# A tokenizer stage without hardware loops, with paired gate products, values made per chunk, two part buffers and one store per part

### Which function is being tuned?

```python
def tok(x, W1, b1, W2, b2, W3, b3):            # x: 4 images, 64 channels, 56 x 56
    t = unfold3x3(x)                           # [b, 3136, 64 channels * 9 taps]
    h1 = relu(t @ W1 + b1)                     # 576 -> 64
    s = sigmoid(h1 @ W2 + b2)                  # 64 -> 576
    return (t * s) @ W3 + b3                   # 576 -> 64

def attn(x, ...):                              # 8 heads of width 8, in float32
    q, k, v = x @ Wq + bq, x @ Wk + bk, x @ Wv + bv
    return softmax(q @ k.T / sqrt(8) + col_bias) @ v @ Wo + bo

h = tok(x, ...)
h = layernorm(h + attn(h, ...))
h = layernorm(h + mixture_of_experts(h, ...))  # 16 experts, the best 2 per token
```

### What does the change do?

The loops over chunks are unrolled. ScalarE writes the output of the first layer twice, on partitions 0 to 63 and on 64 to 127; the second layer's weights stand on both halves too, and the gates of even slots read the lower half, those of odd slots the upper. The gates have four PSUM banks in place of two. The summed chunk is taken out once, not twice. The values are made per chunk, in one bank with the token-major chunk. The buffer of the parts is there twice. The rows of queries and keys lie in DRAM in another order (dimension, then slot), so that one store writes all copies of one part: six stores a chunk in place of twelve. Images load in two pieces. The diff is cut to these points.

```diff
+Q_SLOTS = (slice(0, 3), slice(3, 5), slice(5, 6))
+K_SLOTS = (slice(1, 6, 2), slice(0, 5, 4), slice(2, 3))
+PRODUCTS = 6
+SLOTS = HROWS // HD
+BIAS_SLOT, SHIFT_SLOT = PRODUCTS, PRODUCTS + 1
...
-        self.w2 = keep("tok_w2", [C, NSLOT, P], F32)
+        self.w2 = keep("tok_w2", [P, NSLOT, P], F32)
...
-        h1 = sb("hidden", [C, CH], F32)
+        h1 = sb("hidden", [P, CH], F32)
...
-        hT = sb("h_chunk", [P, CH], F32)
-        hTb = sb("h_image", [P, NP], F32)
-        part = sb("qk_parts_chunk", [P, 3, CH], BF16)
+        h_all = sb("h_image", [P, N], F32)
+        part = [sb(f"qk_parts_chunk{i}", [P, 3, CH], BF16) for i in range(2)]
...
+        BANKS = 4
         p_h1 = bank("p_h1")
-        p_s = [bank("p_s0"), bank("p_s1")]
+        p_s = [bank(f"p_s{i}") for i in range(BANKS)]
         p_h = bank("p_h")
         p_qk = bank("p_qk")
-        p_tm = bank("p_tm")
-        p_v = [bank("p_v0"), bank("p_v1")]
-
...
+                def store(it):
+
+                    b, c = divmod(it, NCH)
+                    sp.dma_start(fill_rows[:, it * FILL:it * FILL + FILL], k.zero[:]).then_inc(filled, 16)
+                    sp.wait_ge(lo_rdy, it + 1)
+                    for i, (d_rows, slots) in enumerate(((k.d_q, Q_SLOTS), (k.d_k, K_SLOTS))):
+                        rows = d_rows[b * H:b * H + H].rearrange("h (d s) n -> (h d) s n", s=SLOTS)
+                        for a, at in enumerate(slots):
+                            copies = len(range(PRODUCTS)[at])
+                            sp.dma_start(rows[:, at, c * CH:c * CH + CH],
+                                         part[it % 2][i * C:i * C + C, a, :].unsqueeze(1).to_broadcast(
+                                             [C, copies, CH])).then_inc(stored[it % 2], 16)
+
+                for it in range(TOTAL):
+                    store(it)
...
                 def gate(it, s):
-                    if s == 0:
-                        pe.wait_ge(h1_rdy, it + 2)
-                    pe.wait_ge(th_rdy, it * NSLOT + max(0, s - 1) + 1)
-                    mm(p_s[s % 2][:, 0:CH], k.w2[:, s, :], h1[:], start=True, stop=True).then_inc(s_sum, 1)
+
+                    half = slice(0, C) if s % 2 == 0 else slice(C, P)
+                    if s < 2:
+                        pe.wait_ge(h1_rdy, 2 * it + 1 + s)
+                    if NSLOT * it + s >= BANKS:
+                        pe.wait_ge(th_rdy, NSLOT * it + s - BANKS + 1)
+                    mm(p_s[(NSLOT * it + s) % BANKS][:, 0:CH], k.w2[half, s, :], h1[half, :],
+                       start=True, stop=True).then_inc(s_sum, 1)
...
+                def queries_keys(it):
+
+                    pe.wait_ge(h_rdy, it + 1)
+                    if it:
+                        pe.wait_ge(r1_rdy, it)
+                    at = it % NCH * CH
+                    mm(p_qk[:, 0:CH], k.wqk[C:P, :], h_all[C:P, at:at + CH], start=True, stop=True).then_inc(qk_sum, 1)
+
+                def tokens_values(it):
+
+                    pe.wait_ge(h_rdy, it + 1)
+                    if it:
+                        pe.wait_ge(v_rdy, value_ops(it - 1))
+                    c = it % NCH
                     for j in range(4):
-                        m = mm(p_tm[0:TM, j * C:j * C + C], hT[C:P, j * TM:j * TM + TM], k.ident[C:P, C:P],
-                               start=True, stop=True)
-                    m.then_inc(tm_sum, 1)
+                        at = c * CH + j * TM
+                        mm(p_tv[0:TM, j * C:j * C + C], h_all[C:P, at:at + TM], k.ident[C:P, C:P], start=True, stop=True)
+                    for j, t in enumerate(new_tiles(c)):
+                        m = min(P, N - t * P)
+                        to = slice((4 + j) * C, (5 + j) * C)
+                        if t == KT - 1:
+                            mm(p_tv[TAIL:P, to], h_all[C:P, t * P:t * P + m], k.wv[C:P, :], start=True, stop=True)
+                        i = mm(p_tv[0:m, to], h_all[C:P, t * P:t * P + m], k.wv[C:P, :], start=True, stop=True)
+                    i.then_inc(tv_sum, 1)
 
                 pe.wait_ge(pad_act, 2)
...
+                for it in range(TOTAL):
+                    if it >= 2:
+                        tokens_values(it - 2)
+                    for s in range(NSLOT):
+                        gate(it, s)
+                    if it:
+                        queries_keys(it - 1)
+                    for s in range(NSLOT):
+                        if it + 1 < TOTAL:
+                            hidden(it + 1, s)
+                        mix(it, s)
+                queries_keys(TOTAL - 1)
+                tokens_values(TOTAL - 2)
+                tokens_values(TOTAL - 1)
...
+                def take_hidden(it):
+                    act.wait_ge(h1_sum, it + 1)
+                    if it:
+                        act.wait_ge(s_sum, it * NSLOT)
+                    for i in range(2):
+                        a(h1[i * C:i * C + C, :], p_h1[0:C, 0:CH], ACT.Relu, bias=k.b1[:]).then_inc(h1_rdy, 1)
+
+                def take_h(it):
+                    act.wait_ge(h_sum, it + 1)
+                    if it >= NCH:
+                        act.wait_ge(tv_sum, it - NCH + 2)
+                    at = it % NCH * CH
+                    a(h_all[C:P, at:at + CH], p_h[C:P, 0:CH], ACT.Identity, bias=k.b3[C:P, :]).then_inc(h_rdy, 1)
...
+                def pad_piece(it):
+
+                    b, c = divmod(it, NCH)
+                    if c == 0:
+                        dve.wait_ge(img_in[0], b * 32 + 64)
+                        dve.wait_ge(h_sum, max(it, 0))
+                    if c == SPLIT_ROWS // 8:
+                        dve.wait_ge(img_in[1], b * 32 + 64)
+                    for dst, at in shifted(b + 1, c * 8, 8):
+                        v.tensor_copy(dst, image[at, c * 8:c * 8 + 8, :]).then_inc(pad_next, 1)
...
+                def middle_part(it):
+                    own = part[it % 2]
+                    dve.wait_ge(hi_rdy, it + 1)
+                    if it:
+                        dve.wait_ge(lo_rdy, it)
+                    v.scalar_tensor_tensor(out=rest[:], in0=p_qk[:, 0:CH], scalar=k.bqk[:], in1=own[:, 0, :],
+                                           op0=ALU.add, op1=ALU.subtract).then_inc(r1_rdy, 1)
+                    if it >= 2:
+                        dve.wait_ge(stored[it % 2], chunk_stores(it - 2))
+                    dve.wait_ge(r1_rdy, it + 1)
+                    v.tensor_copy(own[:, 1, :], rest[:]).then_inc(mid_rdy, 1)
+                    v.tensor_reduce(amax[:, it:it + 1], own[:, 0, :], AX.X, ALU.max,
+                                    apply_absolute_value=True).then_inc(am_rdy, 1)
+
...
+                for it in range(TOTAL):
+                    if it + NCH < TOTAL:
+                        pad_piece(it)
+                    if it >= 2:
+                        take_tokens(it - 2)
+                    for s in range(NSLOT):
+                        gated(it, s)
+                    if it:
+                        middle_part(it - 1)
+                middle_part(TOTAL - 1)
+                take_tokens(TOTAL - 2)
+                take_tokens(TOTAL - 1)
...
```

More of the change, by code:

```diff
@@ L123, in __init__, with slots_of @@
         self.d_w = scratch("expert_weights", [EXP, P, 2 * C + FF], F32)
+def slots_of(d_rows):
+    return d_rows.rearrange("h (d s) n -> h d s n", s=SLOTS)
 def setup_phase(k):
@@ L205, in _ @@
                         load(w[C:P, s, :], by_tap[t])
-                load(w2raw[:], io["L0_tok_W2"])
                 for half in range(2):
+                    load(w2raw[half * C:half * C + C, :], io["L0_tok_W2"])
                     load(b2raw[half * C:half * C + C, :], io["L0_tok_b2"].rearrange("(c t) -> c t", t=K * K))
@@ L218, in _ @@
                 load(k.ident[:], io["c_ident"])
[L220 to L223, removed]
+                for d_rows, name, width in ((k.d_q, "c_q_rows", NP), (k.d_k, "c_k_rows", N)):
+                    sp.dma_start(slots_of(d_rows)[:, :, BIAS_SLOT:SLOTS, :].rearrange("h d s n -> h d (s n)"),
+                                 io[name].unsqueeze(0).to_broadcast([B * H, HD, 2 * width])).then_inc(written, 16)
+                sp.wait_ge(written, 32)
                 sp.wait_ge(rowed, 1)
                 for b in range(B):
-                    sp.dma_start(k.d_k[b * H:b * H + H, BIAS_ROW:SHIFT_ROW, :], rows[:, 0:N]).then_inc(written, 16)
+                    sp.dma_start(slots_of(k.d_k)[b * H:b * H + H, 0:3, BIAS_SLOT, :], rows[:, 0:N]).then_inc(written, 16)
                 sp.wait_ge(written, 16 * (2 + B))
@@ L362, in tok_phase @@
         bmx_all = sb("bound_max_all", [C, 1], F32)
+        BANKS = 4
         p_h1 = bank("p_h1")
-        p_s = [bank("p_s0"), bank("p_s1")]
+        p_s = [bank(f"p_s{i}") for i in range(BANKS)]
         p_h = bank("p_h")
         p_qk = bank("p_qk")
-        p_tm = bank("p_tm")
-        p_v = [bank("p_v0"), bank("p_v1")]
-        img_in = sem("image_loaded")
+        p_tv = bank("p_tokens_values")
```

(173 more changed lines are left out.)

111 lines of the change are left out of this document (22 added, 89 removed).

### What does the profiler show before the change?

How to read it: one execution, slowest core, us unless ns; L and a number is a source line. 1 busy time by engine, 2 the same in 40 slices (tenths; PEclk the granted TensorE clock), 3 DMA queues, 4 the chain that set the end, 5 groups by cost and what they waited for, 6 DMA issues and landing times. The chain is left out here.

```text
span 3116.9 us, 65187 instructions
## 1 busy us (share of the span) xinstructions
PE 2745.0 (88%) x20845; PEld 864.1 (28%) x20845; DVE 1133.9 (36%) x3715; ACT 2436.7 (78%) x3221; POOL 542.4 (17%) x584
## 2 busy tenths in 40 slices
PE   0398989579999999999999999999999999999774
PEld 0134433212222222222222222222222222222253
DVE  6344443202222223333333333333333333333377
ACT  0133233179999999999999999999998999999721
POOL 2200000000000011012222221112222222222253
PEclk9788688589999999999999999999999999999855
DMA  3323332220000123121222322122223222222243
GB/s 86 90 89 120 107 110 101 89 57 25 28 28 28 42 62 86 55 57 54 58 60 56 87 64 58 54 59 57 56 77 82 56 58 57 59 60 57 58 121 78
DMA packets 252001, 209.42 MB, mean 67 GB/s; under 512 B 137080, under 2 KB 245240, under 8 KB 251032
## 3 DMA queue, kind: packets, MB, share of 16 engines
q1 hardware_dynamic: 227176, 183.89, 20.9%
q0 software_dynamic: 15136, 12.91, 2.0%
q10 hardware_dynamic: 9360, 8.52, 1.0%
HBM read 113.07 MB, written 100.11 MB: 68 GB/s over the span
## 5 line engine op out<-in xcount | busy, mean ns | idle before, releaser
L1388 ACT ACTIVATE probs<-p_scores 128x896 f32<-128x896 f32 x2688 | 2216.7, 1009 | 85.4 <-PE p_scores L1241 78.2
L1259 PE MATMUL p_mixed<-probs,stage_v 128*9 128x448 f32 x10752 | 1271.4, 545 | 14.4 <-DVE mixed L1428 11.7
L1241 PE MATMUL p_scores<-stage_q,stage_k 64*128 64x448 bf16 x5376 | 813.3, 358 | 64.0 <-DMA stage_q<-q_rows 27.5
L1241 PEld LDWEIGHTS p_scores<-stage_q,stage_k 64*128 64x128 bf16 x5376 | 203.1, 93 | 1088.8 <-ACT probs L1388 971.0
L1101 POOL DMA_INDIRECT sorted_tokens<-x_token_major,sorted_rows x216 | 204.9, 949 | 1038.4 <-DVE sorted_rows L1566 980.8
L1605 DVE COPY tile_turned<-p_side 64x128 f32<-64x128 f32 x253 | 71.6, 283 | 674.7 <-PE p_side L1310 451.5
L1259 PEld LDWEIGHTS p_mixed<-probs,stage_v 128*9 128x9 f32 x10752 | 160.2, 88 | 349.3 <-issue 175.1
L639 ACT ACTIVATE gate_tanh<-p_s,tok_b_half 128x448 f32<-128x448 f32 x140 | 85.1, 633 | 156.2 <-PE p_s L538 150.7
L545 PE MATMUL p_h<-gated_taps,tok_w 128*64 128x448 f32 x280 | 161.6, 690 | 38.2 <-DVE gated_taps L702 38.2
L1428 DVE COPY mixed<-p_mixed 128x448 f32<-128x448 f32 x112 | 69.6, 622 | 307.1 <-PE p_mixed L1259 306.2
L538 PE MATMUL p_s<-hidden,tok_w 64*128 64x448 f32 x280 | 162.2, 689 | 1.4 <-ACT hidden L633 1.4
(11 more groups left out here) (264 smaller groups left out, 2289.5 us busy)
## 6 DMA issues: line engine op xcount, KB each, us to landing
tile_weights<-expert_weights SPq DMA_DIRECT2D x257, 128.0 KB
sorted_tokens<-zeros SPq DMA_DIRECT2D x28, 920.0 KB, 3.7
mixed_rows<-mixed SPq DMA_DIRECT2D x112, 224.0 KB, 2.3
stage_q<-q_rows SPq DMA_DIRECT2D x112, 112.0 KB, 2.2
tile_tokens<-sorted_tokens SPq DMA_DIRECT2D x322, 32.0 KB
sorted_tokens<-tile_outputs SPq DMA_DIRECT2D x322, 32.0 KB
q_rows<-qk_parts_chunk SPq DMA_DIRECT2D x168, 56.0 KB
k_rows<-qk_parts_chunk SPq DMA_DIRECT2D x168, 56.0 KB
```

Of the source, the lines that this page charges most:

```text
L1241: m = mm(p_sc[u % AHEAD][:, h, 0:CH], kst[p][at, u * P:u * P + P], qst[p][at, :], start=True, stop=True)
L1259: m = mm(p_mx[o32:o32 + HD + 1, 0:CH], vst[p][:, h, t, :], probs[:, t % RING, h, :], start=(r == 0), stop=(r == ROUNDS - 1))
L1388: a(probs[:, u % RING], p_sc[u % AHEAD][:, :, 0:CH], ACT.Exp).then_inc(e_rdy, 1)
```

### How long did it take before?

| | |
|---|---|
| median of three executions | 3107.85 us (3099.09 to 3109.59) |
| the profiled execution: its own time | 3118.66 us |
| its span | 3116.9 us |
| TensorE busy | 2745.0 us (88%) |
| ScalarE busy | 2436.7 us (78%) |
| VectorE busy | 1133.9 us (36%) |
| GpSimd busy | 542.4 us (17%) |

### What was expected?

The prediction took the tokenizer to be bound by the part buffer loop at full clock and TensorE at half clock. It took 148 us off there and some 10 us for the clock: 3108 - 158 = 2950 us, between 2885 and 3015.

### What happened to the run time?

Faster: a run takes 7.6% less time than it did.

| | before | after |
|---|---|---|
| median, measured in one session | 3108.72 us | 2871.57 us (2867.04 to 2873.36) |
| ratio, 95% interval | | 0.9239 (0.9214 to 0.9263) |
| profiled execution: its own time, span | 3118.66, 3116.9 us | 2870.62, 2868.8 us |
| mean granted TensorE clock over the span | 0.922 | 0.958 |
| TensorE, ScalarE, VectorE busy | 88%, 78%, 36% | 89%, 85%, 40% |

The account below looks back on a forecast made before the run.

Parts of the forecast that it names:

- The part buffer loop bounds at full clock, TensorE at half clock: Tokenizer before the change: the one-buffer loop, 14.27 us a chunk, bounds at full clock; TensorE's longer work at half clock.
- The loop leaves the path, and TensorE bounds: Tokenizer: second part buffer and six stores take the loop off the path; TensorE 11.5 us a chunk, VectorE and ScalarE below.
- Paired gates overlap: Tokenizer, TensorE: gates on both row halves overlap, the last with queries and keys; six products in three slots.
- 3.5 us a chunk: Tokenizer, TensorE: saving forecast from overlapping gates, queries and keys, leaving 11.5 us a chunk.
- 28 x 11.5 = 322 us: Tokenizer after the change: TensorE's time for 28 chunks; with about 12 us for start and end, 334 against 482 us.
- start and end: Tokenizer: about 12 us forecast on top of the 322 us of chunks.
- As the gaps of TensorE close, the clock should rather rise: Tokenizer, TensorE's granted clock: rises rather than falls as gaps close, adding some 10 us to the gain.
- The rival: Tokenizer: products do not overlap, clock stays 0.50; TensorE 23.4 us a chunk, time near 3280 us; called improbable, slower 0.03.

### Why the kernel got 237 us faster, and why the prediction was too small

The main cause is that the tokenizer no longer waits for its own stores. Before, one buffer held the three parts of queries and keys, and the next chunk's first part had to wait until the last of twelve stores had landed. At full clock that was a loop of 14.27 us a chunk, while a chunk is worth 7.9 us of engine work after the change. With one buffer and twelve stores put back into the changed kernel and nothing else, it took 2995.7 us, 124 us more, over half of the gain. Six stores with one buffer give back 96 us of that, two buffers with twelve stores 80, both 124: either opens most of the loop, and the two do not add up.

The rest, 113 us, is split by one more run. Writing out the loops alone brought 43 us to the kernel before (3064.9 us): the loop over the buffer shrank from 14.27 to 12.3 us a chunk, since a group of six stores went out in 3.8 us where it had taken 4.7. So 167 of the 237 us belong to that one loop, 43 to its length and 124 to its opening. The remaining 69 us (3064.9 less 2995.7) belong to what lies between those two kernels: values per chunk, paired gates in four banks, the chunk taken out once, images loaded in two pieces, and two things that only the code shows. TensorE makes the five gates in a row, where products of the hidden layer and of the mix stood between them, and ScalarE takes the high part one chunk behind the gates, where it was two. No run took these apart. The trace of the unrolled kernel shows 34 us of excess in the chunks at three image ends, 11 us in those behind and 8 us at the fourth end, which fits the values made in one go; its first take comes 19 us later, which fits the high part taken a chunk later. That these are the shares is argued, not shown.

The shares hold for this order of steps. No run opened the loop in the kernel before, with all else left. A chunk there holds 11.2 us of TensorE's work at full clock, so at most 3.1 of the 14.27 us could have gone from it (an estimate from these two numbers), where 12.05 - 7.9 = 4.2 us went in the changed kernel.

Point by point:

- "The part buffer loop bounds at full clock, TensorE at half clock": right. With the gates paired alone the old kernel gained 7 us (3104.2 against 3110.9), because the interval stayed at 14.25 us. At 0.50, from 328 to 340 us, TensorE had no gap.
- "The loop leaves the path, and TensorE bounds": right. The takes after the change wait for no store, the interval is 7.8 to 8.1 us in most chunks, and TensorE is busy for 231 of 236 us.
- "Paired gates overlap": right; "3.5 us a chunk": too much. With the pairing of the gates taken out of the changed kernel the chunk took 8.9 to 9.2 us in place of 7.9, and the kernel 2900.8 us, 29 us more, about 1.0 us a chunk. That run left queries and keys beside the last gate. The 3.5 us were a share of busy time at a mean clock of 0.78, with records stretched by half clock. The Trainium skill, "TensorEngine Tiling (Array Packing)", section "Key Properties", says that different tiles can load weights and multiply in parallel. This trace agrees for the products, 0.28 us a record paired and 0.41 us unpaired, records of 0.55 us each.
- The step that failed is the term "28 x 11.5 = 322 us" for TensorE. It took 15.0 us a chunk from a phase at a mean clock of 0.78, took 3.5 us off for the pairing, and credited only 10 us for a clock that rises. It came to 231.06 / 28 = 8.25 us a chunk at 0.99. The lines below are single chunks at a granted clock of 1.00 (third from the end), with TensorE's busy time behind the length: the kernel before; its loops written out; its gates paired alone; the changed kernel with one buffer and twelve stores; with the gates not paired; the changed kernel itself:

```profile
308.43:322.70 14.27, 11.19 (x42) 4.09 (x40) 6.80 (x13) 5.26 (x9) 1.03 (x1) 1.00 0.34 115
291.47:303.77 12.30, 11.18 (x41) 4.00 (x41) 6.86 (x13) 5.25 (x10) 1.03 (x1) 1.00 0.40 133
401.10:415.35 14.25, 10.77 (x42) 3.94 (x40) 6.80 (x13) 5.88 (x10) 1.03 (x1) 1.00 0.34 114
416.09:428.14 12.05, 8.68 (x46) 4.41 (x46) 5.21 (x10) 5.37 (x9) 1.04 (x1) 1.00 0.44 134
216.67:225.82 9.15, 9.15 (x50) 4.69 (x48) 7.46 (x15) 5.58 (x11) 1.03 (x1) 1.00 0.64 195
208.29:216.17 7.88, 7.88 (x50) 4.01 (x46) 7.20 (x14) 5.38 (x11) 1.04 (x1) 1.00 0.71 212
```

- At full clock a chunk of the kernel before kept TensorE busy for 11.2 us, without the values, which take 26.6 / 28 = 0.95 us a chunk in the changed kernel. So the base was about 12.1 us and not 15.0 (an estimate from these rows): 2.9 us or 81 us in all too much, where 10 were credited. Part of that sits in the products of the values, which ran behind a gap at half clock, 413 ns a record, and take 277 ns now.
- From 12.1 to 8.25 us are 3.9 us a chunk, near the 3.5 that were taken off, but by luck. The pairing is worth 264.23 / 28 - 8.25 = 1.2 us of it, from the run without it. The rest is not in the hardware loops (11.18 us with them written out) and at most 0.8 us of it in the loop over the buffer (8.68 us with it back). It lies in the order of the products, the four banks or the other changes, and no run says in which.
- The miss of 78 us adds up: TensorE 322 - 231 = 91 us, less the 10 credited, plus 7 for start and end (12 forecast, 236 - 231 = 5 idle), less 10 by which the profiled execution of the kernel before lay above the median.
- "As the gaps of TensorE close, the clock should rather rise": right in its direction. The low clock came with the gaps and went with them. Before, at the end of an image:

```profile
224.00:226.00 2.00, 0.27 (x1) 0.00 (x0) 1.34 (x3) 1.57 (x3) 0.18 (x1) 1.00 0.96 394
226.00:228.00 2.00, 0.62 (x4) 0.28 (x5) 1.86 (x3) 0.00 (x0) 0.85 (x1) 1.00 0.00 0
228.00:230.00 2.00, 2.00 (x5) 0.33 (x3) 0.00 (x0) 0.63 (x1) 0.00 (x0) 0.51 0.22 57
...
236.00:238.00 2.00, 2.00 (x11) 2.00 (x11) 0.00 (x0) 0.00 (x0) 0.00 (x0) 0.50 0.26 70
```

ScalarE had stood idle for 3.9 us before its take at 223.89 us. TensorE waits for gated taps that come behind that take: it has no work for 3.1 us, until 227.38 us. The granted clock (third column from the end) falls from 1.00 to 0.50, the 1.2 GHz level, and the values of the image are then made at that level. With the loop put back into the changed kernel the mean clock of the phase was 0.83; with one buffer and six stores, where TensorE was busy 94% of the phase, it was 0.98. While the loop bounded, the low clock cost next to nothing: with the loop put back, a chunk granted 0.72 and one granted 1.00 took 12.06 and 12.05 us.

- The rival, products that do not overlap and a clock held at 0.50, did not happen in either half: records overlap, and the clock of the phase was 0.99.

### What carries over to other kernels?

Where an engine's busy time was recorded at a mixed clock, read it from a stretch at full clock before it enters a sum (11.2 us here, not 15.0): if the change closes the gaps with which the clock fell, the whole term shrinks with the clock, not only the part that was removed. A single buffer whose release is a DMA's landing is a loop with its own period (make, issue, land, repeat). Measure that period by the interval between two takes, and expect little from faster compute until it is open (7 us here). Halving the number of stores and doubling the buffer open the same loop, so do not add up their gains.

### What did the runs show of the hardware that was not expected?

- In the kernel before, a store in a hardware loop holds the SP queue for about 0.78 us, written out with constant addresses for 0.64 us (4.69 against 3.81 us for six). The store instruction itself takes 0.60 to 0.61 us in both (medians); the loop adds short register instructions between the stores. For twelve stores a chunk that is 2 us, 43 us of the kernel, without a change to what is moved. Written-out stores are not always that fast: with two buffers and twelve stores, where the queue never paused, most groups of six behind the zero fill took 4.4 us.
- One store that writes three copies of a tile (168 KB) was issued in the same 0.64 us (three stores in 1.92 us) and landed in 2.6 us, where one with a single copy (56 KB) landed in 2.1 us. The Trainium skill, "DMA: Bandwidth & Descriptors", section "Anatomy of one DMA — SWDGE (gpsimd) path", says of another issuing path that many descriptors can go out before their added cost shows. On the SP queue this trace shows no longer issue for three times the bytes either, only the landing 0.5 us later.
- The clock can fall without one long gap. In the changed kernel with the loop put back TensorE waited 1.1 us before 210.50 us and 2.15 us before 218.45 us, and 0.50 was granted from 218 us on. In the kernel before, gaps of 3.1 us ended at 297.66 and 311.93 us with 1.00 granted all through, and after the next one, which ended at 326.20 us, the clock fell. With TensorE busy 49.27 of 50 us, in the kernel with one buffer and six stores, it stayed at 1.00.
